# Attention scores from two 64-row halves of restacked heads, with wide maxima and exps

**Profile.** One profiled execution on the slowest core, in us unless ns is written; L12 is line 12 of the kernel. 1 busy time (PEld: TensorE's weight loads), 2 busy tenths in 40 slices (PEclk: granted clock), 3 DMA queues, 4 the chain that ended last, 5 costly groups with the idle time before them and its releaser, 6 DMA issues. The chain is left out here.

```text
span 1184.9 us, 28910 instructions
## 1 busy us (share of the span) xinstructions
PE 922.6 (78%) x9125; PEld 567.2 (48%) x9125; DVE 818.9 (69%) x2375; ACT 614.6 (52%) x1205; POOL 586.4 (49%) x766
## 2 busy tenths in 40 slices
PE   4789888898989999989658889898954843886750
PEld 2455555555545555555325545555532632565540
DVE  2688878877867877777447888888766851974620
ACT  2466555665546666665335656556623732965400
POOL 4444445444435555544153554544405773277775
PEclk9899999999989999999869999999976985998875
DMA  7433333332343333332252211222110133354333
GB/s 201 94 95 77 75 87 93 93 83 71 98 91 87 94 93 93 90 82 66 61 101 52 51 45 31 50 53 55 50 31 23 50 119 101 88 102 49 29 34 27
DMA packets 183182, 87.88 MB, mean 74 GB/s; under 512 B 110160, under 2 KB 179536, under 8 KB 182864
## 3 DMA queue, kind: packets, MB, share of 16 engines
q1 hardware_dynamic: 169840, 76.14, 25.6%
q0 software_dynamic: 12128, 8.86, 5.5%
q10 hardware_dynamic: 1152, 2.10, 0.7%
HBM read 42.87 MB, written 44.19 MB: 73 GB/s over the span
## 5 line engine op out<-in xcount | busy, mean ns | idle before, releaser
L1134 DVE TENSOR_REDUCE negmax<-BK 128x4 f32<-128x512 f32 x384 | 254.3, 682 | 34.1 <-PE BK L555 33.7
L1385 POOL TENSOR_TENSOR KM<-KS,headmask 96x512 f16<-96x512 f16 (+1 forms) x192 | 195.9, 1039 | 164.4 <-DMA KS<-kstack_b 66.0
L834 ACT ACTIVATE PR<-BK 128x512 f32<-128x512 f32 x384 | 209.5, 592 | 76.9 <-PE BK L545 36.6
L545 PE MATMUL BK<-QS,KM 128*128 128x128 f16 x1536 | 174.4, 221 | 0.0
L545 PEld LDWEIGHTS BK<-QS,KM 128*128 128x128 f16 x1536 | 130.6, 99 | 39.5 <-issue 9.6
L555 PE MATMUL BK<-KM,QS 96*128 96x512 f16 (+1 forms) x384 | 149.4, 389 | 0.0
L826 ACT ACTIVATE KM<-KS,headmask 96x512 f16<-96x512 f16 (+1 forms) x192 | 127.9, 715 | 21.2 <-PE BK L545 7.0
L845 ACT COPY OTs<-BO 128x256 f32<-128x256 f32 x96 | 35.8, 372 | 176.8 <-PE BO L563 176.8
L563 PE MATMUL BO<-PR,Vc 128*32 128x128 f32 x3072 | 124.4, 278 | 0.0
L1155 DVE COPY QS<-BK 32x256 f16<-32x256 f16 x192 | 54.3, 283 | 92.9 <-PE BK L569 90.9
L1433 POOL DMA_INDIRECT out<-eo,orow x40 | 64.8, 1619 | 58.6 <-issue 53.2
(11 more groups left out here) (314 smaller groups left out, 2299.0 us busy)
## 6 DMA issues: line engine op xcount, KB each, us to landing
XE<-hid SPq DMA_DIRECT2D x8, 650.0 KB, 5.7
arena<-XE SPq DMA_DIRECT2D x7, 650.0 KB, 5.2
QS<-qstack_a SPq DMA_DIRECT2D x32, 128.0 KB, 2.1
KS<-kstack_a SPq DMA_DIRECT2D x32, 128.0 KB, 2.1
KM<-in_w SPq DMA_DIRECT2D x14, 256.0 KB, 4.0
QS<-qstack_b SPq DMA_DIRECT2D x32, 96.0 KB, 1.9
KS<-kstack_b SPq DMA_DIRECT2D x32, 96.0 KB, 2.0
QS<-qstack_c SPq DMA_DIRECT2D x32, 96.0 KB, 1.9
```

The costliest lines, as they stand in the source:

```text
L545: last = pe.matmul(o, KM[par][:, g, hh, :], QS[par][:, g, :], start=False, stop=end and not s.tanh)
L834: nc.scalar.activation(PR[:, HG * g:HG * g + HG, :].rearrange("p h n -> p (h n)"), BK[g][:], ACT.Exp).then_inc(s.t["e"], 1)
L1134: nc.vector.tensor_reduce(negmax[:, HG * g:HG * g + HG], BK[g][:].rearrange("p (h n) -> p h n", h=HG), AX.X, ALU.max, negate=True).then_in ...
L1385: last = nc.gpsimd.tensor_tensor(masked[fpar][0:rows, :, hh, :], keys[fpar][0:rows], bc(headmask16[0:rows, hh:hh + 1], 2, [rows, G, P]), A ...
```

**Timings so far.**

| | before |
|---|---|
| time, median of 3 runs | 1189.83 us (1187.61 to 1190.35) |
| span of the profiled execution | 1184.9 us |
| TensorE matmul busy | 922.6 us (78%) |
| VectorE busy | 818.9 us (69%) |
| ScalarE busy | 614.6 us (52%) |
| GpSimd busy | 586.4 us (49%) |
| DMA packets | 183182, of them under 512 B 110160 |

**Reference program.**

```python
# 16 heads of 8 channels, per sequence
scores = einsum('bhid,bhjd->bhij', Q, K) / sqrt(8)
scores = scores + lambda_attn * einsum('bhie,bhje->bhij', tanh(Q) @ J_attn, tanh(K))  # stage a only
scores = where(causal, -inf, scores)             # stage b: attn_mask, stage c: causal over (s, b)
out = einsum('bhij,bhjd->bhid', softmax(scores), V)
x = x + out @ Wo.T + bo
# then: layer norm, router, top-2 experts of capacity 1280, gelu(x @ w1) @ w2, scatter-add
```

**Change tried.** Q and K are stacked so that each head has own rows: head pairs share a column slot, one in rows 0 to 47 (0 to 23 in stages b and c), the other in rows 64 and on. A score matmul is then one head, 128 columns, with 48 or 24 rows. K is masked nowhere. The maximum is a single fp16 value, transposed once a tile, and subtracted by a selection matmul (`SEL`, `SH`) of its own for each head. Two banks form a pair BP, and a maximum and an exp take 1024 columns. Q and K are fetched once a chunk, from rows of 8 KB. The weights are permuted on the chip at the start (`WP`), which gives the new row order. Stages a and b form one pipeline without a drain between them. The expert buffers are laid out with ten consecutive rows a partition.

```diff
-        mT = [BK[2 * i][0:2 * H, 0:P // 2].bitcast(F16) for i in range(2)]
+        BP = [ctx.enter_context(nc.psum_tensor(f"BP{u}", [P, 2 * 512], F32)) for u in range(2)]
+        BK = [BP[g // 2][:, (g % 2) * 512:(g % 2 + 1) * 512] for g in range(G)]
+        mT = BK[3][:, 0:P // 2].bitcast(F16)
...
-                def scores_by_query(par, g):
-                    pe.matmul(BK[g][:], identb[:], bc(mask[:], 1, [P, HG, P]), start=True, stop=False)
-                    pe.matmul(BK[g][:], QS[par][0:s.rows, g, :],
-                              KM[par][0:s.rows, g].rearrange("p h n -> p (h n)"),
-                              start=False, stop=True).then_inc(s.t["s_m"], 1)
+            def scores_by_query(tile, u):
+                mask, c = MASK[tile.s.name], tile.k
+                at, rows = slice(c * P, (c + 1) * P), tile.s.rows
+                for i in range(2):
+                    pe.matmul(BK[2 * u + i], identb[:], bc(mask[:], 1, [P, HG, P]), start=True, stop=False)
+                for hh in range(HG):
+                    for i in range(2):
+                        own = slice(HALF * i, HALF * i + rows)
+                        last = pe.matmul(BK[2 * u + i][:, hh * P:(hh + 1) * P], QA[tile.buf][own, HG * u + hh, at],
+                                         KA[tile.buf][own, HG * u + hh, at], start=False, stop=(hh == HG - 1))
+                last.then_inc(tile.s.t["s_m"], 1)
+            def scores_by_key(tile, u):
+                maskT, c = MASKT[tile.s.name], tile.k
+                at, rows = slice(c * P, (c + 1) * P), tile.s.rows
+                for i in range(2):
+                    pe.matmul(BK[2 * u + i], identb[:], bc(maskT[:], 1, [P, HG, P]), start=True, stop=False)
+                for hh in range(HG):
+                    for i in range(2):
+                        own = slice(HALF * i, HALF * i + rows)
+                        pe.matmul(BK[2 * u + i][:, hh * P:(hh + 1) * P], KA[tile.buf][own, HG * u + hh, at],
+                                  QA[tile.buf][own, HG * u + hh, at], start=False, stop=False)
+                for hh in range(HG):
+                    for i in range(2):
+                        own = slice(HALF * i, HALF * i + H)
+                        last = pe.matmul(BK[2 * u + i][:, hh * P:(hh + 1) * P], SEL[own, HG * u + hh, :],
+                                         SH[tile.par][own, :], start=False, stop=(hh == HG - 1))
+                last.then_inc(tile.s.t["s_t"], 1)
...
@@ in the program of TensorE @@
+            def attend(front, mid, tail, beside):
+                t = SA.t
+                if front:
+                    if front.k == 0:
+                        pe.wait_ge(loaded[front.buf], 64 * front.loads)
+                    wait(pe, t["e"], 2 * front.n - 3)
+                    if mid and not tail:
+                        pe.wait_ge(t["mx"], 2 * mid.n + 1)
+                    scores_by_query(front, 0)
+                if tail:
+                    wait(pe, t["x"], tail.n)
+                    pe.wait_ge(t["oc"], tail.n + 1)
+                    for i in range(2):
+                        last = pe.transpose(pvO[:, i * P:(i + 1) * P], OTs[:, i * P:(i + 1) * P], ident[:])
+                    last.then_inc(t["ott"], 1)
+                if front:
+                    wait(pe, t["e"], 2 * front.n - 2)
+                    if mid and not tail:
+                        pe.wait_ge(t["sh"], mid.n + 1)
+                    scores_by_query(front, 1)
+                beside()
+                if mid:
+                    if front:
+                        pe.wait_ge(t["mx"], 2 * front.n + 1)
+                    pe.wait_ge(t["sh"], mid.n + 1)
+                    scores_by_key(mid, 0)
+                if tail:
+                    pe.wait_ge(t["o"], tail.n + 1)
+                    wait(pe, t["ot"], tail.n)
+                    pe.transpose(oT, O[:].rearrange("p h d -> p (h d)"), ident[:]).then_inc(t["otr"], 1)
+                if front:
+                    pe.wait_ge(t["mx"], 2 * front.n + 2)
+                    pe.transpose(mT, negmax[:].rearrange("p i c -> p (i c)")[:, 0:P], ident16[:]).then_inc(t["mtr"], 1)
+                if mid:
+                    if front:
+                        pe.wait_ge(t["sh"], front.n + 1)
+                    scores_by_key(mid, 1)
+                    pe.wait_ge(t["v"], mid.n + 1)
+                    wait(pe, t["oc"], mid.n)
+                    values(mid, 0)
+                if tail:
+                    pe.wait_ge(t["ot"], tail.n + 1)
+                    pe.matmul(yO, OTn[:], WT[tail.s.name + "o"][:], start=True, stop=True).then_inc(t["wo"], 1)
+                if mid:
+                    values(mid, 1)
...
@@ in the program of ScalarE @@
+            def attend(front, mid, tail, beside):
...
+                for u in range(2):
+                    if mid:
+                        act.wait_ge(t["s_t"], 2 * mid.n + u + 1)
+                        wait(act, t["pv"], 2 * mid.n + u - 1)
+                        nc.scalar.activation(PR[:, SL * u:SL * u + SL, :].rearrange("p h n -> p (h n)"),
+                                             BP[u][:], ACT.Exp).then_inc(t["e"], 1)
...
@@ in the program of VectorE @@
+            def maxima(tile, u):
+                t = tile.s.t
+                dve.wait_ge(t["s_m"], 2 * tile.n + u + 1)
+                nc.vector.tensor_reduce(negmax[:, :, SL * u:SL * u + HG],
+                                        BP[u][:].rearrange("p (i h n) -> p i h n", i=2, h=HG), AX.X, ALU.max,
+                                        negate=True).then_inc(t["mx"], 1)
@@ in the program of VectorE @@
+            def attend(front, mid, tail, beside):
+                t = SA.t
+                beside()
+                if front:
+                    maxima(front, 0)
+                if tail:
...
+                if front:
+                    maxima(front, 1)
+                    dve.wait_ge(t["mtr"], front.n + 1)
+                    nc.vector.tensor_copy(SH[front.par][:], mT).then_inc(t["sh"], 1)
...
-            attend(SA, SB)
-            attend(SB, None)
+            stage_loop(pe, SA, None, SB, attend, before, after, beside)
+            stage_loop(pe, SB, SA, None, attend, before, after, beside)
```

More of the change, by code:

```diff
@@ L33 @@
 GS = 32 // VW
+SL = H // 2
+HALF = 64
 E, FF = 8, 512
@@ L67, in bc, with nothing, __init__ @@
     return ap.unsqueeze(axis).to_broadcast(shape)
[L70 to L83, removed]
-        rc = c - 1 if s.name == done and not first else None
+def nothing():
+    pass
+class Tile:
+    def __init__(self, stage, t, k, buf, chunk=None, loads=None):
+        self.s, self.t, self.n = stage, t, stage.before + t
+        self.k, self.par, self.buf = k % C, k % 2, buf
+        self.chunk, self.loads = chunk, loads
@@ new lines, in stage_loop, with body, tile @@
+def stage_loop(eng, s, prev, nxt, step, before, after, beside=None, lead=2, done="c"):
+    def body(c, b, half, ps, pc, first=False):
+        rc = c - 1 if s.name == done and not first else None
+        if ps:
+            ps.pb = (b + lead) % 2
+        def tile(k):
+            if k >= 0:
+                return Tile(s, C * c + k, k, b, c, s.chunks // 2 + half + 1)
+            if first:
+                return Tile(prev, T + k, k, 1) if prev else None
+            return Tile(s, C * c + k, k, 1 - b)
@@ L85, in body @@
         for k in range(C):
             before(k, ps, pc, rc)
-            step(at(c, k), None if first and k < 1 else at(c, k - 1), None if first and k < 2 else at(c, k - 2),
-                 (lambda: beside(k, ps, pc, rc)) if beside else nothing)
+            step(tile(k), tile(k - 1), tile(k - 2), (lambda: beside(k, ps, pc, rc)) if beside else nothing)
             after(k, ps, pc, rc)
[L91 to L102, removed]
+    def ahead(c):
+        return (s, c + lead) if c + lead < NC else (nxt, c + lead - NC)
+    body(0, 0, 0, *ahead(0), first=True)
+    body(1, 1, 0, *ahead(1))
+    with eng.Fori(1, NC // 2 - 1) as i:
+        for b in range(2):
+            body(2 * i + b, b, i, s, 2 * i + b + lead)
@@ L105, in prologue @@
+    for b in range(2):
+        body(NC - 2 + b, b, NC // 2 - 1, *ahead(NC - 2 + b))
+    if nxt is None:
+        last = [Tile(s, T - 1 - j, C - 1 - j, 1) for j in range(2)]
+        step(None, last[0], last[1], nothing)
+        step(None, None, last[0], nothing)
+        if s.name == done:
+            for k in range(C):
+                for part in (before, beside, after):
+                    if part:
+                        part(k, None, None, NC - 1)
 def prologue(s, before, after, beside=None, chunks=2, early=C):
@@ L110, in prologue @@
     for c, k in steps:
+        s.pb = c % 2
         for part in (before, beside, after):
@@ L178, in build @@
         jbd = sb("jbd", [D, D])
+        WP = {n: sb("wp_" + n, [D, D]) for n in ("aq", "ak", "bq", "bk", "cq", "ck", "jbd")}
         vecs = sb("vecs", [P, 9])
@@ L206, in build @@
```

(163 more changed lines are left out.)

243 lines of the change are left out of this document (45 added, 198 removed).

**After the run.** Run time went up by 5.8%.

The kernel after takes 1255.05 us (1248.81 to 1266.19, 4 runs) against 1188.72 us (1186.47 to 1190.35, 4 runs) of the kernel before. The ratio is 1.058, with a 95% interval of 1.0518 to 1.0641: slower by 66 us. It is above the predicted range.

What follows compares the result with a forecast made beforehand. The prediction took TensorE to set the pace where the change acts, with one serial chain added: 1190 - 21 + 36 + 20 - 8 + 2 - 3 = 1216 us, put at 1208 for some overlap, range 1145 to 1245.

Steps and rivals of the forecast that it cites:

- Without projections a tile is a chain of 7.5 us: Attention tile: the added serial chain, from first scores through maxima, exp and last values to the next first scores, takes 7.5 us.
- 8.5 us a tile in the first stage and 8.3 in the others: Attention stages: projections stand inside the 7.5 us chain, 1.05 us a tile in the first stage, 0.8 later.
- The first stage gains 21 us, the second loses 36, the third 20: Attention stages, 32 tiles each: 0.7 us a tile gained in the first, 1.1 lost in the second, perhaps 0.6 in the third.
- Joining the first two stages saves 8 us: Between first and second stage: one drain is saved, 17.3 us less a tile's 9, so 8 us.
- Permuting the weights costs 2 us, larger packets at the experts save 3: Outside the attention tiles: preparing permuted weights adds 2 us, and larger packets at the experts save 3 us.
- A score matmul costs 0.045 us if the halves overlap: TensorE's 48 score matmuls a tile: 0.045 us each, against 0.057 before, if the two 64-row halves overlap.
- The work taken off ScalarE, VectorE and GpSimd: Removed masking of K and split of the maximum: mostly lie beside TensorE, so their time does not come off directly.

**Why the prediction was wrong.**

The direction was right: the change is slower. Its time, 1208 us with a range to 1245, was 47 us too low. The step that failed is the sum's silence on TensorE's clock: all its tile times, 8.5 us in the first stage and 8.3 in the others, were worked out at the full clock that the kernel before had, and no term stood for a lower one. The runs show about 60 us in its place.

The main cause of the slowdown is that TensorE lost its full clock in the attention stages: about 60 of the 72 us of the profiled run, by the estimate below. Two things in the change bring this about together. The new order makes every tile a serial chain (scores, maximum, division, maximum, transpose, scores, exp, values), in which TensorE waits; and the score matmuls of the second and third stage (b and c) fill 24 rows in each 64-row half of the array. The clock fell to half for 2 x 0.04 x 270 + 2 x 0.13 x 268 + 2 x 0.12 x 274 = 157 us of the three stages, where the kernel before had it nearly throughout (0.99, 1.00, 1.00). Changing either side alone gives most of it back. Issuing these matmuls with 48 rows, the added ones holding zeros, takes the kernel from 1255.1 to 1215.4 us, and the clock of the second stage from 0.87 to 1.00. Taking the maxima over half of the keys, which shortens the chain, takes the kernel to 1159.0 us, with the clock at 1.00 in the second stage and 0.97 in the third although their matmuls keep the 24 rows. Eleven unread matmuls added into the waits of each step give 1222.6 us.

How much of the loss is the clock? In the profiled run (span 1257.0 us against 1184.9, 72 us slower) I put in, for each tile that met the half clock, the time of a tile at the same place of a chunk at full clock (the same run's, or that with the added matmuls). That gives 261 instead of 269.9 us for the first stage, 243 instead of 268.2 for the second and 247 instead of 274.2 for the third: an estimate of about 60 us for the clock and 12 for everything else. The 12 are a balance: the chain costs some 30 us in the second and third stage, and the first stage (17) and the joined stages (11) give most of that back. So without the clock the kernel would take some 1195 us, and the forecast of 1208 would have been 13 too high; its oversized tiles hid a part of the missing term. At 1195 against 1188.7 us the direction would hardly have shown, so that it came out as forecast is in the main luck: most of the loss has a cause that the forecast did not have.

Point by point, on these figures:

- "Without projections a tile is a chain of 7.5 us": 7.36 us measured at full clock. That the chain sets the pace, and not TensorE, which is shown busy for 89% of the second stage, is shown by the halved maxima: 6.64 us a tile, also at full clock. This step held.
- "8.5 us a tile in the first stage and 8.3 in the others": at full clock 8.4 (261/31), 7.8 (243/31) and 8.0 (247/31). The later stages were overstated by 0.3 to 0.5, as the last tiles of each have little projection work beside them (7.36 us).
- "The first stage gains 21 us, the second loses 36, the third 20": the stages change by about -17, +21 and +9 us at full clock, by the estimate above; as measured with the clock by -7.9, +46.0 and +36.6. (The products, printed as 0.7 x 32 = 21 and 1.1 x 32 = 36, come out with unrounded tile times only; rounded they are 22 and 35.)
- "Joining the first two stages saves 8 us": 19.5 us between their tiles became 8.7, so 10.8.
- "Permuting the weights costs 2 us, larger packets at the experts save 3": the first tile comes 3.9 us later in the kernel after (at 67.6 for 63.7 us), but with 48 rows of old values and with the halved maxima, which prepare the weights in the same way, it comes at 63.9 and 63.6 us, so the permuting costs next to nothing on the path. The part behind the last tile is 0.8 us shorter (311.5 for 312.3). The packets fell from 183182 to 67550 and moved nothing on the path.
- "A score matmul costs 0.045 us if the halves overlap": eight take 0.40 us with 0.22 for the last to end, so (0.40 - 0.22)/7 = 0.026 us. Two of them, one in each half, take 0.05 us together, no more than one alone took before (0.057), so the two halves overlap in full. The term was oversized, but TensorE waits in the chain anyway, so the 48 x 0.019 = 0.9 us a tile bought little. The Trainium skill, "TensorEngine Tiling (Array Packing)", section "Key Properties", says that different tiles can load weights and multiply in parallel; the 0.026 us agree.
- The work taken off ScalarE, VectorE and GpSimd (131, 225 and 187 us of busy time) was taken to lie beside TensorE. That fits: all of it together can have given no more than the 17 us that the first stage gained at full clock, and no run separates its share.

The Trainium skill, "TensorE: Matmul & The Clock Gate", section "What's actually happening", says that the clock has two levels, 1.2 and 2.4 GHz, and that the gate goes by how busy the array has been of late. The trace agrees on the two levels (0.50 and 1.00). The busy time that the profile shows does not tell the runs apart: in the second stage it is 239.16 of 268 us at a clock of 0.87, and with the 48 rows, the added ones zeros, 218.11 of 248 us at 1.00. Why the rows make a difference could not be seen here, and no number of rows but 24 and 48 was run.

**What to carry to other kernels.**

Work that is taken off engines beside the path brings little (here 131, 225 and 187 us of busy time came off three engines, and the kernel became slower), and an order that makes fewer and wider steps can turn an engine that was full into one that waits: write down the chain of one tile before counting busy time. Then ask what the clock will do: where TensorE had the full clock and was hardly idle (203.49 of 222 us busy in the second stage before), a shorter, narrower or more often waiting TensorE may lose it, and the loss can exceed that of the waits themselves (here about 60 us against 12). A narrow matmul can be issued with more rows of zeros, which here cost 0.11 us of a 7.36 us tile and returned 40 us; shortening the chain by halving the maxima returned 96.

**What was not expected of the hardware.**

The same matmuls issued with more rows had a higher granted clock: stage b with 24 rows in each half had 0.87, with 48 rows 0.97 when they held old values (1211.9 us) and 1.00 when they held zeros (1215.4 us). Stage a, with 48 rows from the start, kept the full clock until its last two chunks.

In the run with the added matmuls alone, TensorE stood still in stage b, by its waits between 450 and 460 us:

```profile
PE BP L565 <- issue: 3.8, 1, 3.8
PE BP L569 <- issue: 2.0, 1, 2.0
```

Here "issue" is time in which the engine waited for nothing that the profile shows. A half clock followed, and this tile took 16.4 us; stage c had one of 17.0 us. The kernel after has one such pause too, of 2.2 us at 797 us in stage c, and the kernel before has none in its attention stages. The instruction queue q8 moved 33 packets before, 77 after and 102 in this run, and in this run four of them between 449 and 461 us, as many as in the 40 us ahead. So a longer program may be what it pays for; no run tested that, and the cause stays open.
